# A gated scan and a mixture of experts on one core: numerators on GpSimd, scatters split by pick, the late units' table spread over the units, the first chunk's results summed on VectorE

## What was changed

The multiply and the add of the numerator move from VectorE to GpSimd. GpSimd starts them when the product of denominator and gate (both) is made, does the add in two halves, and begins the second half after the first gated half. The eight scatters of a chunk are split: four (the first pick) in their old place, four (the second pick) one step later, behind the numerators of the next chunk but one. The block that lays out the late units leaves its place ahead of the last chunk's add_shared; its twelve parts stand behind the splits of units 0 to 11. At the end VectorE adds the first chunk's two results itself, TensorE sums chunks 1 to 7, and ScalarE takes more of the rows of chunks 3 to 5 (FIN_ACT).

```diff
@@ gpsimd: numerators, and the scatters split by pick @@
+            def numerators(c):
+
+                pool.wait_ge(p_done, c.n + 1)
+                pool.wait_ge(bv_done, c.n + 1)
+                pool.wait_ge(both_done, c.n + 1)
+                g_.tensor_tensor(ap_[:, :], expd[:, 0, 1, :], state[c.par][:, 1, 0:CH], ALU.mult).then_inc(ap_done, 1)
+                pool.wait_ge(ap_done, c.n + 1)
+                for i in range(2):
+                    half = slice(i * CH // 2, (i + 1) * CH // 2)
+                    if i == 1:
+                        pool.wait_ge(gated_done, c.n * 2 + 1)
+                    g_.tensor_tensor(num[:, half], ap_[:, half], bv[:, half], ALU.add).then_inc(num_done, 1)
...
-            def scatter(c):
+            def scatter(c, k):
+
+                if k == 0:
+                    pool.wait_ge(ids_done, c.n * 2 + 2)
+                    pool.wait_ge(mixrow_done, c.n * 2 + 2)
+                    pool.wait_ge(slot_done, c.n + 1)
+                    hold_wait()
+                for t in range(TILES):
...
-            def step(q):
-                row_fields(q)
-                scatter(q)
+            def step(c, q, p):
+                if c is not None:
+                    numerators(c)
+                if p is not None:
+                    scatter(p, 1)
+                if q is not None:
+                    row_fields(q)
+                    scatter(q, 0)
...
-            step(Chunk(0, 0))
-            step(Chunk(0, 1))
-            with pool.Fori(1, CHUNKS // 2) as h:
-                step(Chunk(h, 0))
-                step(Chunk(h, 1))
+            step(Chunk(0, 0), None, None)
+            step(Chunk(0, 1), Chunk(0, 0), None)
+            step(Chunk(1, 0), Chunk(0, 1), Chunk(0, 0))
+            step(Chunk(1, 1), Chunk(1, 0), Chunk(0, 1))
+            with pool.Fori(2, CHUNKS // 2) as h:
+                step(Chunk(h, 0), Chunk(h - 1, 1), Chunk(h - 1, 0))
+                step(Chunk(h, 1), Chunk(h, 0), Chunk(h - 1, 1))
+            step(None, Chunk(CHUNKS // 2 - 1, 1), Chunk(CHUNKS // 2 - 1, 0))
+            scatter(Chunk(CHUNKS // 2 - 1, 1), 1)
@@ vector: gated_out and its caller @@
                     v.reciprocal(inverse[:, half], both[:, half]).then_inc(inverse_done, 1)
-                    if i == 0:
-                        dve.wait_ge(num_done, c.n + 1)
-                    elif q is not None:
+                    if i == 1 and q is not None:
                         choose_max(q)
+                    dve.wait_ge(num_done, c.n * 2 + i + 1)
                     dve.wait_ge(inverse_done, c.n * 2 + i + 1)
...
-                    numerator_a(c)
                     join(c)
-                    numerator_b(c)
@@ vector: the late units' table @@
                     keep_counts(1, CHUNKS)
-                    late_units()
...
+            def late(i):
...
+                if i == 0:
+                    dve.wait_ge(counted_done, 2)
+                    link(v.tensor_tensor(tile_i[:, :], counts[1][:, :], consts[:, K_EN:K_EN + E], ALU.add))
...
+                elif i == 11:
+                    v.memset(unit_w[:, :], 0.0).then_inc(table_ready, 1)
...
                 unit_split(n - 1)
+                if n <= 12:
+                    late(n - 1)
@@ the end @@
-                if k >= 4:
+                if k > 4:
                     pe.wait_ge(total_done, k - 3)
...
-            for k in range(CHUNKS):
+            for k in range(1, CHUNKS):
                 sum_results(k)
...
-                dve.wait_ge(sums_ready, k + 1)
+                dve.wait_ge(sums_ready, k)
...
+            def add_first():
+
+                dve.wait_ge(yl_in[0], 16)
+                rows_0 = base[:, 0:TILES, :]
+                v.tensor_tensor(rows_0, rows_0, yl[0][:, :, 0:C], ALU.add).then_inc(first_done, 1)
+                dve.wait_ge(first_done, 1)
+                v.tensor_tensor(rows_0, rows_0, yl[0][:, :, C:2 * C], ALU.add).then_inc(total_done, 1)
...
-            final_norm(2, [lambda: finish(1, 3), lambda: finish(1, 4), lambda: finish(1, 5)])
+            final_norm(2, [lambda: finish(1, 5)])
...
-FIN_ACT = [4, 4, 4, 3, 2, 2, 2, 1]
+FIN_ACT = [4, 4, 4, 4, 4, 3, 2, 1]
```

More of the change, by code:

```diff
@@ L299, in build @@
         yl_in = [sem(f"yl_in{i}") for i in range(CHUNKS)]
+        first_done = sem("first_done")
         total_done = sem("total_done")
@@ L796, in scan_q @@
                 v.tensor_tensor_scan(S[:, 2, 1:CH + 1], expd[:, 1, 0, :], expd[:, 0, 0, :], S[:, 2, 0:1], ALU.mult, ALU.add).then_inc(q_done, 1)
[L798 to L805, removed]
             def old_part(c):
@@ L1096, in made @@
                 dve.wait_ge(table, links[0])
[L1098 to L1119, removed]
             def unit_places(g):
@@ L1185, in early @@
                     v.memset(unit_w[:, :], 0.0).then_inc(table_ready, 1)
[L1187 to L1191, removed]
+            def late(i):
+                U, at = GU[1], OFF[1]
+                iota = consts[:, K_IU:K_IU + U]
                 made()
[L1193 to L1203, removed]
@@ new lines, in late @@
+                if i == 0:
+                    dve.wait_ge(counted_done, 2)
+                    link(v.tensor_tensor(tile_i[:, :], counts[1][:, :], consts[:, K_EN:K_EN + E], ALU.add))
+                    link(v.tensor_scalar(done_row[:, :], done[:, 0:1], float(UT), None, ALU.mult))
+                elif i == 1:
+                    link(v.tensor_scalar(tile_n[:, :], tile_i[:, :], UT.bit_length() - 1, None, ALU.logical_shift_right))
+                elif i == 2:
+                    link(v.tensor_copy(tile_t[:, :], tile_n[:, :]))
+                elif i == 3:
+                    link(v.tensor_tensor(tile_f[:, :], tile_t[:, :], done[:, 0:E], ALU.subtract))
+                    link(v.tensor_scalar(room[:, :], tile_t[:, :], -float(UT), float(CAP), ALU.mult, ALU.add))
+                elif i == 4:
+                    link(v.tensor_tensor_scan(cum[:, :], ones8[:, :], tile_f[:, :], 0.0, ALU.mult, ALU.add))
+                    link(v.scalar_tensor_tensor(out=skip[:, :], in0=done[:, 1:E + 1], scalar=float(UT), in1=room[:, :],
+                                                op0=ALU.mult, op1=ALU.add))
+                elif i == 5:
+                    link(v.tensor_tensor(past[:, 0:U, :], iota.unsqueeze(2).to_broadcast([P, U, E]),
+                                         cum[:, :].unsqueeze(1).to_broadcast([P, U, E]), ALU.is_ge))
+                elif i == 6:
+                    link(v.tensor_reduce(unit_e[:, at:at + U], past[:, 0:U, :], AX_X, ALU.add))
+                    link(v.tensor_tensor(past_r[:, 0:U, :], past[:, 0:U, :],
+                                         skip[:, :].unsqueeze(1).to_broadcast([P, U, E]), ALU.mult))
+                elif i == 7:
+                    link(v.tensor_reduce(unit_p[:, 0:U], past_r[:, 0:U, :], AX_X, ALU.add))
+                    link(v.tensor_scalar(unit_w[:, 0:U], unit_e[:, at:at + U], float(E - 1), None, ALU.min))
+                elif i == 8:
+                    unit_places(1)
+                elif i == 9:
+                    unit_rows(1)
+                elif i == 10:
+                    unit_codes(1)
+                elif i == 11:
+                    v.memset(unit_w[:, :], 0.0).then_inc(table_ready, 1)
@@ L1305, in finish @@
                     v.tensor_scalar(row, row, f_rstd[g][:, j:j + 1], f_shift[g][:, j:j + 1], ALU.mult, ALU.add).then_inc(fin_dve[k], 1)
-            for k in range(*FINAL[0]):
+            def add_first():
[4 more added lines that the diff above has]
+                v.tensor_tensor(rows_0, rows_0, yl[0][:, :, C:2 * C], ALU.add).then_inc(total_done, 1)
+            add_first()
+            final_stats(0, 0)
+            for k in range(1, FINAL[0][1]):
                 add_results(k)
@@ L1334, in row_fields @@
                 g_.tensor_copy(field[:, :, 1], top_f[:, 0, :]).then_inc(ids_done, 1)
-            def scatter(c):
[L1338 to L1345, removed]
-            def step(q):
-                row_fields(q)
-                scatter(q)
+            def scatter(c, k):
[5 more added lines that the diff above has]
+                for t in range(TILES):
+                    g_.indirect_dma_start(sorted_x, bass.IndirectOffsetOnAxis(ap=slot[c.par][:, k, t:t + 1].bitcast(U32), axis=0),
+                                          rows[c.par][:, t, :], None).then_inc(scattered[c.par], 16)
+            def step(c, q, p):
[6 more added lines that the diff above has]
+                    scatter(q, 0)
             pool.wait_ge(consts_in, 48)
```

## What the kernel has to compute

```python
no = jnp.maximum(o, u + kt); A = jnp.exp(o - no); Bc = jnp.exp(u + kt - no)
y = (A * p + Bc * vt) / (A * q + Bc)              # the numerator is A * p + Bc * vt
no2 = jnp.maximum(w + o, kt); A2 = jnp.exp(w + o - no2); B2 = jnp.exp(kt - no2)
carry = (A2 * p + B2 * vt, A2 * q + B2, no2)
...
x = _layernorm(x + einsum(sigmoid(r) * wkv, W_output))
...
_, top_idx = jax.lax.top_k(sigmoid(raw + routing_bias), 2)
top_w = jax.nn.softmax(take_along_axis(sigmoid(raw), top_idx))
shared_out = sum over 2 shared experts of gelu(x @ Wfc_sh.T) @ Wproj_sh.T
routed_out = sum over the 2 chosen of top_w * (gelu(x @ Wfc_r.T) @ Wproj_r.T)
x = _layernorm(x + x + shared_out + routed_out)
```

## Where the time went without the edit

| what | value |
|---|---|
| time, median of 3 runs | 378.19 us (376.69 to 379.41) |
| the profiled execution: time, span | 378.15 us, 376.3 us |
| busy over the span: PE, DVE, ACT, POOL | 82%, 82%, 58%, 43% |
| one step of the chunk loop, 109.8 to 133.7 us: PE, DVE, ACT, POOL busy | 21.44, 23.07, 15.51, 10.49 us |
| units, 225 to 339 us: PE, DVE busy | 112.16, 92.70 us |
| end, 339 to 376 us: PE, DVE, ACT busy | 15.45, 20.63, 8.79 us |
| TensorE starts the first final sum; VectorE starts the first, second and third add | 347.65; 351.13, 352.84, 354.56 us |
| GpSimd's memset of 128x256 f32 | 0.311 us |

### One profiled run, no edit

The page is one execution under the profiler, slowest core; times in us unless marked ns, Lnnn a source line. Parts: engine busy times, 40 slices in busy tenths (PEclk is TensorE's granted clock), DMA queues, the critical chain, the costliest instruction groups (busy, mean ns, idle before and its releaser), DMA issues.

```text
span 376.3 us, 9111 instructions
## 1 busy us (share of the span) xinstructions
PE 309.8 (82%) x2792; PEld 237.8 (63%) x2792; DVE 309.4 (82%) x979; ACT 217.1 (58%) x404; POOL 163.6 (43%) x173
## 2 busy tenths in 40 slices
PE   3656989898899988997776879999999999990960
PEld 1232574675656757566455669999899999980420
DVE  2899899999999999999897368888788888770696
ACT  1606548567386573866825546776777767760054
POOL 0000007337064280642704447777767777773000
PEclk9975899999999999999999998999999999995895
DMA  7303002021120121200105128333333231103915
GB/s 235 114 0 85 2 28 93 23 72 64 38 85 29 41 93 34 85 29 3 50 9 119 58 72 174 95 94 104 93 89 89 75 83 56 46 28 104 341 59 167
DMA packets 29545, 29.72 MB, mean 79 GB/s; under 512 B 4396, under 2 KB 25133, under 8 KB 29376
## 3 DMA queue, kind: packets, MB, share of 16 engines
q1 hardware_dynamic: 24960, 20.66, 20.2%
q0 software_dynamic: 4544, 8.54, 6.9%
HBM read 17.34 MB, written 12.75 MB: 80 GB/s over the span
## 4 chain that ended last, share of the span: by engine, by line
DVE 48%; PE 37%; issue 6%; ACT 4%; DMA 3%; DVEq 0%; POOLq 0%; SPq 0%; POOL 0%; ACTq 0%
PE ps L528 14%; PE ps L512 14%; DVE inverse L827 7%; DVE state L796 3%; DVE state L787 3%; PE ps L497 2%; DVE state L768 2%; PE ps L587 2%; DVE bst L883 2%; ACT x L633 2%; DVE both L819 1%; DVE aq L809 1%; DVE gated L833 1%; DVE bst L1290 1%; DVE num L805 1%
## 5 line engine op out<-in xcount | busy, mean ns | idle before, releaser
L1367 POOL DMA_INDIRECT routed_y<-ys,unit_id x78 | 82.5, 1058 | 29.0 <-issue 24.9
L1344 POOL DMA_INDIRECT sorted_x<-rows,slot x64 | 70.2, 1098 | 18.6 <-issue 18.3
L439 PEld LDWEIGHTS ps<-sh_raw,hid 128*128 128x128 f32 x512 | 65.2, 191 | 14.3 <-ACT hid L654 4.9
L439 PE MATMUL ps<-sh_raw,hid 128*128 128x128 f32 x512 | 67.4, 277 | 3.2 <-ACT hid L654 3.2
L512 PE MATMUL ps<-ux,rt_w 128*128 128x256 f16 x468 | 58.8, 276 | 1.0 <-ACT ux L660 1.0
L654 ACT ACTIVATE hid<-ps 128x512 f32<-128x512 f32 x64 | 37.4, 597 | 37.5 <-PE ps L430 37.4
L528 PE MATMUL ps<-rt_w,hid_h 128*128 x624 | 57.0, 220 | 0.2
L1257 DVE SCALAR_TENSOR_TENSOR hid_l<-hid,hid_h 128x512 f16<-128x512 f32 x78 | 54.3, 696 | 2.7
L528 PE MATMUL ps<-rt_w,hid_l 128*128 x312 | 54.5, 219 | 0.0
L528 PEld LDWEIGHTS ps<-rt_w,hid_h 128*128 128x128 f16 x624 | 49.8, 98 | 1.5 <-issue 0.5
L430 PE MATMUL ps<-x1t,sh_w 128*128 128x512 f16 x192 | 50.5, 378 | 0.0
(11 more groups left out here) (161 smaller groups left out, 487.3 us busy)
## 6 DMA issues: line engine op xcount, KB each, us to landing
xs<-sorted_x SPq DMA_DIRECT2D x39, 132.0 KB, 2.4
stage<-in_w_rt SPq DMA_DIRECT2D x8, 512.0 KB, 3.4
rt_w<-routed_y SPq DMA_DIRECT2D x8, 512.0 KB, 7.5
xt<-in_xT SPq DMA_DIRECT2D x8, 256.5 KB, 3.2
out<-base SPq DMA_DIRECT2D x8, 256.0 KB, 2.4
routed_y<-ys,unit_id POOLq DMA_INDIRECT x78, 2.4
sorted_x<-pad SPq DMA_DIRECT2D x9, 132.0 KB
sh_raw<-in_w_sh SPq DMA_DIRECT2D x1, 1024.0 KB, 6.8
```

What stands on the lines that cost most here:

```text
L439: mm = nc.tensor.matmul(Y[:, t * C:(t + 1) * C], HID[f % 4][:, t * P:(t + 1) * P], sh_raw[:, 1, f * P:(f + 1) * P], start=(f == 0 and t == ...
L1344: g_.indirect_dma_start(sorted_x, bass.IndirectOffsetOnAxis(ap=slot[c.par][:, k, t:t + 1].bitcast(U32), axis=0), rows[c.par][:, t, :], Non ...
L1367: g_.indirect_dma_start(routed_y, bass.IndirectOffsetOnAxis(ap=unit_id[:, n % MR, k:k + 1].bitcast(U32), axis=0), ys[n % YR][:, k, :], Non ...
```

## Forecast, written ahead of the run

The prediction took VectorE to bound the chunk loop, busy 23.07 of a step's 23.9 us. Gains of 6.4 (loop), 1.3 (late table) and 0.8 us (end) sum to 8.5 us, giving 369.7 us, range 366.0 to 374.5 with 8 chances in 10.

## Timing with the edit

New time over old: 0.9892, so faster.

The changed kernel takes 374.50 us, the median of 13 runs (373.38 to 376.35); beside it the kernel before took 378.19 us (376.23 to 383.40, 13 runs). The ratio is 0.9892, with a 95% interval of 0.9865 to 0.9919: faster by about 4.1 us. The profiled execution took 373.75 us, with a span of 371.5 us.

The account below looks back on a forecast made before the run.

Parts of the forecast that it names:

- 6.4 us from the chunk loop: Chunk loop: after GpSimd handovers and VectorE's wait, 0.8 us a step is left, 6.4 us over eight chunks.
- VectorE bounds the chunk loop, and TensorE can follow: Chunk loop: VectorE busy 23.07 of a step's 23.9 us; TensorE waits 1.28 us for the second gated half.
- Two passes are 1.2 us a step: Chunk loop: two 128x512 passes leave VectorE, each 0.60 us from the add's start to the reciprocal's.
- GpSimd's passes cost VectorE 0.4 us of waiting: First gated half: GpSimd's multiply and half add, 2.1 us with handovers beside a 1.75 us reciprocal, make VectorE wait.
- The late table is worth 1.3 us: Last chunk: table holds VectorE from 219.89 to 223.56, TensorE waits 1.94 us for base; moving it gains some 1.3 us.
- The end is worth 0.8 us: Kernel's end: TensorE skips one sum, VectorE takes two adds of 0.7 while idle, ScalarE is fuller; 0.8 us gained.
- the skipped sum: Kernel's end: one sum fewer on TensorE, priced at 1.7 us at full speed.
- The strongest way to slower: reciprocals hold GpSimd's two-input passes: Chunk loop: numerators start 1.75 us late, each step loses 0.9 us, about 383 us; slower by over 1% given 0.07.
- The tiny GpSimd operation: Chunk loop before the change: a two-input GpSimd operation of 1.03 us, taken as held until VectorE's 1.22 us pass ended.

## Looking back

### Why the prediction was right in direction and too large in size

The forecast was 369.7 us, 8.5 us below the kernel before: 6.4 us from the chunk loop, 1.3 from the late units' table, 0.8 from the end. It came out at 374.50 us, at the upper edge of the range, and 4.1 us faster (ratio 0.9892, 0.9865 to 0.9919), less than half of the gain forecast. The step that failed first is the price of the two passes taken off VectorE: 1.2 us a step was forecast and 0.89 us came free. The gain of the end was not seen either.

**The main cause of the gain is that VectorE no longer computes the numerators.** With that part of the change alone the kernel took 375.63 us, a ratio of 0.9916, or 3.2 us. Started early, beside VectorE's two-input passes, the same numerators gave nothing (380.73 us, ratio 1.0027), so it is not the move alone that pays but the move into the time of the reciprocals.

1. *VectorE bounds the chunk loop, and TensorE can follow.* Right. With the numerators left out on both engines a step fell from 23.86 to 23.12 us, below the 23.39 of the change, so TensorE was not the limit. Its wait for the second gated half shrank from 1.28 to 0.69 us in one step, as forecast.

2. *Two passes are 1.2 us a step.* This is the term that was mis-sized, and it failed first. From the start of den to the start of the reciprocal the time fell from 2.39 to 1.50 us: 0.89 us. The two passes had filled the handovers between three that depend on one another (denominator, its product with the gate, reciprocal): an independent pass started 0.08 us before its forerunner ended, and a dependent one 0.03 to 0.11 us after. The kernel without numerators, with nothing on GpSimd to wait for, has the same 1.50 us. Over eight chunks the 0.31 us are 2.5 of the 4.4 us by which the gain fell short.

3. *GpSimd's passes cost VectorE 0.4 us of waiting.* Nearly right: 0.31 us by the profile, 2.41 instead of 2.12 us from reciprocal to reciprocal. The multiply took 1.09 us where 1.2 was estimated, half the add 0.72 where it was 0.6. VectorE needs 0.69 us for the 512 columns; the Trainium skill, GPSIMD Engine Reference, section 3.1, gives GpSimd's add as 1.96 times as long as VectorE's at 2048 columns; here the multiply was 1.6 times as long at 512. The second gated half comes another 0.07 us later, behind the choice of experts (top). So 0.89 less 0.29 less 0.07 is 0.53 us; 0.47 us a step was measured, where 0.8 was forecast. Over eight chunks that is 3.8 us instead of 6.4.

4. *The late table is worth 1.3 us.* In the trace, right at its place: base came 18.76 us behind that of the chunk before instead of 20.15, the wait of TensorE fell from 1.94 to 0.56 us, and the units took as long as they had. With the table alone moved the time fell by 0.9 us, ratio 0.9976, with an interval (0.9939 to 1.0013) that reaches 1, so no gain in time is shown.

5. *The end is worth 0.8 us.* Not borne out. With the old end put back the kernel took 374.89 us, ratio 0.9875 (0.9819 to 0.9930), not to be told from the whole change. In the traces the skipped sum saved 1.2 us: from TensorE's first sum to VectorE's third add it was 6.91 us before, and 5.70 us from the first sum to the last of the two adds that remained. But TensorE began 1.4 us later after its last unit (11.03 us instead of 9.64), since it had to wait for the second chunk's rows. The forecast had priced the skipped sum at full speed, 1.7 us, and had left this wait out. The sum that comes first runs at the lower level of the clock, 1.2 GHz, whichever chunk it is: 3.5 us before, for the first chunk, 3.8 after, for the second (granted clock 0.50 from 346 to 350 us before, from 342 to 346 us after). The rows moved to ScalarE shortened the chain of small operations of the last norms by 0.8 us, which the forecast had counted on, but then ScalarE ended last, at 368.06 us against VectorE's 366.81. Its end came 17.35 us after the first small operation of the final norm, where VectorE's had come 16.91 us after it. From that operation to the end of the span it is 20.79 us, and 20.06 to 20.31 us in seven executions with the old end.

6. *The strongest way to slower: reciprocals hold GpSimd's two-input passes.* They don't: the multiply ran its 1.09 us beside a reciprocal that kept its 1.75. The tiny GpSimd operation that the fear came from had ended together with a pass of VectorE of 1.22 us, and that pass has two inputs. That it was held by it is likely but was not tested; what the early start shows is that two-input passes of the two engines stretch each other, 0.69 to 1.40 us and 1.09 to 1.45 us.

The parts alone, 3.2 and 0.9 us, with an end worth nothing, add to the 4.1 us measured. That they fit so well is luck: each has an interval of more than 1 us to either side, and the numerators without the split, with the old table and the old end, gave the whole ratio by themselves (0.9890). Only the loop's step and the last chunk's base are shown in rows; the loop's 3.8 to 5 us in the traces against 3.2 us in the times is not settled. Stretches at the low clock, which come and go between executions at 1.7 to 5 us of TensorE's full speed each, are as large as that difference: the mean granted clock of all runs was 0.946 after, 0.944 with the numerators and the split alone, and for the kernel before 0.951 over 19 runs on one occasion and 0.944 over 13 on another.

The split of the scatters was not a condition of the gain. With all eight in their old place the kernel took 374.02 us (ratio 0.9890, 0.9830 to 0.9949), as the eighth ended within 0.03 us of the moment at which the numerators could start.

### What to carry to other kernels

- To price passes taken off a full engine, take the time from the start of the pass before them to the start of the pass behind them, and ask whether those two depend on one another: of two passes of 0.60 us only 0.89 us came free.
- Work moved to GpSimd belongs beside VectorE's one-input operations, such as a reciprocal. Beside a two-input one it doubled that one and gave the whole gain back.
- Before skipping the first piece of work of a stage, look when the second can begin. Here the skipped sum saved 1.2 us and its successor's rows made TensorE start 1.4 us later; the successor also paid for the low clock at the start.

### What the runs showed of the hardware

- A two-input pass of VectorE (SCALAR_TENSOR_TENSOR, 128x512) and a two-input pass of GpSimd slow each other: 0.69 to 1.40 us and 1.09 to 1.45 us. The pass of VectorE that had begun first, den, kept its 0.67 us; the one behind it was stretched.
- GpSimd's multiply of 128x512 f32 takes 1.09 us and its add of 128x256 0.72 us, both with a reciprocal of VectorE beside them.
- TensorE's clock fell to its lower level for some 3.4 us behind waits of 0.56 and 1.19 us (the changed kernel) or of 1.94 us (the kernel before), and for some 10 us behind waits of 1.85 and 1.11 us (the old end put back). Behind waits of 1.59 and 1.19 us in the kernel before, and of 0.58 and 1.19 us and then 1.71 and 1.12 us with the scatters not split, it did not fall.
